# The last quarter of a feed-forward part in two pieces, the squares and one load on ScalarE, and a new order of the work

**Profile.** The page is one execution under the profiler, slowest core; times in us unless marked ns, Lnnn a source line. Parts: engine busy times, 40 slices in busy tenths (PEclk is TensorE's granted clock), DMA queues, the critical chain, the costliest instruction groups (busy, mean ns, idle before and its releaser), DMA issues.

```text
span 147.8 us, 3202 instructions; the slowest of 8 cores (144.8 to 147.8 us)
## 1 busy us (share of the span) xinstructions
PE 130.6 (88%) x1272; PEld 94.4 (64%) x1272; DVE 96.4 (65%) x177; ACT 75.6 (51%) x99; POOL 50.3 (34%) x80
## 2 busy tenths in 40 slices
PE   5055969999899999999998999999999999999690
PEld 1043848777667566766655666678676867888570
DVE  0458633698989778879778997737542158385723
ACT  7693144341114773179964557684897934405030
POOL 5138300100069661453041007494448060124110
PEclk9999999999999999999999999999999999999999
DMA  3999269690000699132000000000000001000111
GB/s 129 186 263 335 84 226 250 204 320 0 4 9 1 138 364 333 34 135 78 2 13 0 4 0 0 4 6 2 4 0 4 0 0 71 7 0 0 71 71 71
DMA packets 9582, 12.66 MB, mean 86 GB/s; under 512 B 856, under 2 KB 7136, under 8 KB 9440
## 3 DMA queue, kind: packets, MB, share of 16 engines
q1 hardware_dynamic: 9568, 12.46, 27.5%
HBM read 4.98 MB, written 1.05 MB: 41 GB/s over the span
## 4 chain that ended last, share of the span: by engine, by line
PE 76%; DVE 7%; DMA 6%; ACT 4%; issue 3%; SPq 2%; DVEq 0%; ACTq 0%
PE ring L539 18%; PE ring L432 12%; PE pv_bank L514 11%; PE ring L457 9%; PE ring L494 8%; DMA qk_sb<-k_w 6%; PE ring L563 5%; DVE rmax L773 3%; PE ring L523 3%; PE ring L469 2%; PE pv_bank L380 2%; PE ring L531 2%; ACT PT L635 1%; DVE rmax L765 1%; SPq L299 1%
## 5 line engine op out<-in xcount | busy, mean ns | idle before, releaser
L635 ACT ACTIVATE PT<-ring 128x1024 f32<-128x1024 f32 x40 | 39.4, 1027 | 11.9 <-PE ring L494 11.6
L773 DVE TENSOR_REDUCE rmax<-ring 128x2 f32<-128x768 f32 (+1 forms) x32 | 33.6, 1086 | 5.0 <-PE ring L469 4.7
L932 POOL TENSOR_SCALAR_AFFINE_SELECT PT<-PT 128x512 f32<-128x512 f32 (+1 forms) x24 | 18.8, 790 | 19.1 <-ACT PT L635 19.1
L457 PE MATMUL ring<-Ks,Qs 64*128 64x256 f32 (+3 forms) x128 | 20.9, 379 | 1.5 <-DVE rmax L765 0.4
L432 PE MATMUL ring<-hT,qk_sb 128*128 128x256 f32 x64 | 18.3, 444 | 2.7 <-DMA qk_sb<-k_w 1.6
L514 PE MATMUL pv_bank<-PT,Va 128*32 128x256 f32 (+1 forms) x384 | 20.0, 347 | 0.1
L494 PE MATMUL ring<-Qs,Ks 64*128 64x256 f32 (+1 forms) x192 | 18.8, 304 | 0.6 <-DVE rmax L773 0.4
L432 PEld LDWEIGHTS ring<-hT,qk_sb 128*128 128x128 f32 x64 | 13.8, 224 | 6.2 <-ACT hT L601 3.6
L938 POOL TENSOR_TENSOR rs<-nw,powers 128x2 f32<-128x2 f32 x8 | 5.8, 723 | 32.0 <-DVE nw L707 32.0
L494 PEld LDWEIGHTS ring<-Qs,Ks 64*128 64x128 f32 x192 | 13.2, 186 | 5.1 <-issue 2.7
L765 DVE TENSOR_REDUCE rmax<-ring 128x6 f32<-128x768 f32 x16 | 14.7, 951 | 1.4 <-PE ring L469 1.3
(11 more groups left out here) (82 smaller groups left out, 174.8 us busy)
## 6 DMA issues: line engine op xcount, KB each, us to landing
Ks<-post_area SPq DMA_DIRECT2D x12, 256.0 KB, 2.7
Qs<-post_area SPq DMA_DIRECT2D x12, 256.0 KB, 3.9
xin<-x SPq DMA_DIRECT2D x4, 256.0 KB, 7.2
late_sb<-late_w SPq DMA_DIRECT2D x4, 256.0 KB, 5.2
gated_w<-mod_w SPq DMA_DIRECT2D x1, 1024.0 KB, 11.4
out<-post_area SPq DMA_DIRECT2D x4, 256.0 KB, 2.0
mod_sb<-mod_w SPq DMA_DIRECT2D x1, 512.0 KB, 6.1
gate_sb<-gate_rows SPq DMA_DIRECT2D x2, 256.0 KB, 4.6
```

The source lines that it names most:

```text
L457: mm(ring[:, banks[par], at:at + w], Qs[b][rows, n, q * P:(q + 1) * P], Ks[b][rows, n, 0:w], start=(at == 0), stop=False, skip_group_check ...
L635: fn(PT[:, k % PT_PAIRS, :, :], pair(("score", s, o, v)), ACT.Exp, scale=SCALE).then_inc(taken["act"], 1)
L773: v.tensor_reduce(out=rmax[:, s, qh, n:H:PAIRS], in_=banks[:, :, 0:(qh + 3) * P], axis=AX.X, op=ALU.max)\
L932: g_.affine_select(out=part, in_=part, compare_op=ALU.is_ge, fill=0.0, base=0, pattern=[[0, 2], [0, heads], [1, P]], channel_multiplier=-1 ...
```

**Starting point.**

| | before |
|---|---|
| time, median of 3 runs | 149.3 us (149.0 to 149.76) |
| the profiled execution's own time | 149.57 us |
| its span (slowest core) | 147.8 us (cores: 144.8 to 147.8) |
| TensorE (PE) busy | 130.6 us, 88% |
| VectorE (DVE) busy | 96.4 us, 65% |
| ScalarE (ACT) busy | 75.6 us, 51% |
| GpSimd (POOL) busy | 50.3 us, 34% |
| the chain that ended last | PE 76%, DVE 7%, DMA 6%, ACT 4%, issue 3% |
| granted TensorE clock | 1.0 of full speed in every slice |

**Reference program.**

```python
mod = (_silu(c) @ wmod).reshape(16, 6, 1, 256)
sa, ca, ga, sb, cb, gb = (mod[:, n] for n in range(6))
ga = (2 * (ga >= 0) - 1) * jnp.maximum(jnp.abs(ga), 0.25)      # gb alike
h = _layernorm(x) * (1 + ca) + sa
x = x + ga * causal_attention(h, in_proj_weight, out_proj_weight)
h = _layernorm(x) * (1 + cb) + sb
h_prev = h moved by one token, zero in front
xr, xk = mu_r * h + (1 - mu_r) * h_prev, mu_k * h + (1 - mu_k) * h_prev
x = x + gb * (sigmoid(xr @ W_r.T) * (square(relu(xk @ W_k.T)) @ W_v.T))
```

**Modification.**

- The feed-forward part of the last stage, with its output product, is done in two chunks of 128 tokens: five chunks 0 to 4 stand where four stages stood, and the steps `attn_t`, `out_proj`, `stats2`, `norm2`, `xn2_t`, `mix`, `key`, `rec`, `value` and `finish` go by chunks. A chunk of 128 tokens has operations of half the columns.
- The square of the relu is ScalarE's, right behind the relu. It was GpSimd's for stages 0 and 1 and VectorE's for 2 and 3.
- The first modulation weights (512 KB) are loaded from ScalarE's DMA queue as its first instruction. They were SyncE's second load.
- There is a path for norms on ScalarE, but NORMS_ON_ACT is empty, so that VectorE still does all of them. Semaphores of several steps are split into one for each.
- The list of steps is new: the loads, the 14 `warm` steps, the projections and values, the maxima, scores and the steps of the end all stand elsewhere.

```diff
@@ -16,11 +16,15 @@
 JQ = T // 2
 ROWS = 4 * D
 STAGES = 2 * B
+CHUNKS = ((0, 0, 2), (1, 0, 2), (2, 0, 2), (3, 0, 1), (3, 1, 1))
+LAST = len(CHUNKS) - 1
 MAX_STEPS = (8, 16)
 SCORE_STEPS = (3, 7)
 PT_PAIRS = 10
 BANKS = 7
-DVE_MIX = (2, 3)
+DVE_MIX = (2, 3, 4)
+NORMS = STAGES + len(CHUNKS)
+NORMS_ON_ACT = ()
 QUARTER = P // 4
 HP = P // 2
 SCALE = 1.0 / D ** 0.5
...
 SCHEDULE = """
-load 0; load 5; load 4; stats1 0 0; load 1; warm 0; fill 1 0; warm 1; load 9; warm 2; norm1 0 0; silu; load 7; warm 3;
-stats1 0 1; load 3; mod 0; mod_t 0; load 2; fill 0 0; fill 1 1; load 8; load 11; stats1 1 0; load 6; norm1 0 1;
-xn_t 0 0; stack 0 1 0; warm 4; proj 0 1 0; norm1 1 0; stack 0 0 0; proj 0 0 0; warm 5; xn_t 0 1; proj 0 0 1; xn_t 1 0;
-stats1 1 1; proj 0 1 1; proj 1 0 0; warm 6; max 0 0-1; norm1 1 1; max 0 2; proj 1 1 0; warm 7; xn_t 1 1; mod 1;
-load 13; max 0 3-5; load 10; values 0 1; max 0 6-7; max 1 0; stack 0 1 1; max 1 1; values 0 0; max 1 2; stack 0 0 1;
-max_t 0; gate; gate_load; warm 8; max 1 3-5; proj 1 0 1; fill 0 1; max 1 6-7; score 0 0 0; warm 9; values 1 0;
-stack 1 0 0; max 1 8; score 0 0 1; max 1 9; warm 10-11; stack 1 1 0; score 0 0 2; warm 12; max 1 10; score 0 1 0;
-warm 13; score 0 1 1; mask 0 0; max 1 11; stack 1 0 1; pv 0 0 0; score 0 1 2; max 1 12-13; pv 0 0 1; max 1 14-15;
-values 1 1; max 2 0; load 12; max_t 1; mask 0 1; fold 0; max 2 1-2; pv 0 1 0; proj 1 1 1; max 2 3; score 1 0 0;
-max 2 4; pv 0 1 1; score 1 0 1; max 2 5; score 1 0 2; head_t 0 0; max 2 6; stack 1 1 1; score 1 0 3-4; head_t 0 1;
-max 2 7; mask 1 0; score 1 0 5; max 3 0; attn_t 0; score 1 0 6; max 3 1; score 1 1 0; max_t 2; max 3 2-3; mask 1 1;
-score 1 1 1; pv 1 0 0; score 1 1 2; max 3 4-5; pv 1 0 1; max 3 6; score 1 1 3; max 3 7; score 1 1 4; max 3 8-10;
-score 1 1 5; out_proj 0; score 1 1 6; max 3 11; mod_t 1; score 2 0 0; stats2 0; max 3 12; mask 2 0; pv 1 1 0;
-max 3 13; score 2 0 1; mask 2 1; score 2 0 2; norm2 0; pv 1 1 1; score 2 1 0; max 3 14; pv 2 0 0; head_t 1 0;
-score 2 1 1-2; max 3 15; head_t 1 1; fold 1; pv 2 0 1; max_t 3; mix 0; xn2_t 0; attn_t 1; pv 2 1 0-1; out_proj 1;
-score 3 0 0; mask 3 0; score 3 0 1; head_t 2 0; key 0; score 3 0 2; head_t 2 1; score 3 0 3; stats2 1; attn_t 2;
-square 0; score 3 0 4-6; out_proj 2; score 3 1 0-2; pv 3 0 0-1; stats2 2; score 3 1 3; mask 3 1; norm2 1-2;
-score 3 1 4-5; rec 0; score 3 1 6; xn2_t 1; value 0; pv 3 1 0; mix 1; finish 0; pv 3 1 1; xn2_t 2; head_t 3 0-1;
-rec 1; square 1; attn_t 3; mix 2; key 1; out_proj 3; stats2 3; norm2 3; square 2; finish 1; key 2; value 1; rec 2;
-xn2_t 3; mix 3; value 2; key 3; rec 3; square 3; value 3; finish 2-3
+silu; load 4; mod 0; warm 0; stats1 0 0; norm1 0 0; mod_t 0; warm 1-4; fill 1 0; warm 5-6; stats1 0 1; warm 7-8;
+load 0; xn_t 0 0; stats1 1 0; warm 9; norm1 0 1; load 7; fill 0 0; load 1-2; warm 10; proj 0 1 0; norm1 1 0; load 9;
+stats1 1 1; load 8; load 3; load 6; values 0 0; xn_t 0 1; proj 0 0 0-1; norm1 1 1; stack 0 1 0; xn_t 1 0; proj 0 1 1;
+proj 1 1 0; values 1 0; max 0 0-1; xn_t 1 1; max 0 2; stack 0 0 0; max 0 3-4; stack 0 1 1; mod 1; max 0 5; fill 1 1;
+max 0 6; stack 0 0 1; max 0 7; stack 1 1 0; proj 1 0 0; warm 11; max 1 0; fill 0 1; max 1 1; max_t 0; proj 1 0 1;
+max 1 2-3; proj 1 1 1; max 1 4-5; values 0 1; max 1 6; mask 0 0; stack 1 1 1; score 0 0 0; stack 1 0 0; max 1 7-8;
+warm 12; score 0 0 1; stack 1 0 1; max 1 9; gate; max 1 10; score 0 0 2; max 1 11; mask 0 1; load 13; mask 1 0;
+warm 13; mod_t 1; max 1 12; score 0 1 0; max 1 13; pv 0 0 0; max 1 14-15; score 0 1 1; pv 0 0 1; max 2 0; score 0 1 2;
+max 2 1; max_t 1; max 2 2; load 11; mask 1 1; max 2 3-4; pv 0 1 0; max 2 5-6; pv 0 1 1; score 1 0 0; max 2 7;
+score 1 0 1-2; load 10; max 3 0; score 1 0 3; head_t 0 0; score 1 0 4; max 3 1-2; fold 0; gate_load; values 1 1;
+max 3 3; score 1 0 5-6; head_t 0 1; max 3 4; score 1 1 0; max 3 5; max_t 2; score 1 1 1-2; max 3 6; pv 1 0 0;
+max 3 7-9; pv 1 0 1; max 3 10; score 1 1 3; max 3 11; attn_t 0; score 1 1 4-6; out_proj 0; fold 1; max 3 12-14;
+pv 1 1 0; stats2 0; score 2 0 0-1; load 12; max 3 15; mask 2 0; pv 1 1 1; max_t 3; mask 2 1; score 2 0 2; norm2 0;
+score 2 1 0-1; head_t 1 0; xn2_t 0; head_t 1 1; mix 0; score 2 1 2; mask 3 0; pv 2 0 0-1; score 3 0 0; attn_t 1;
+mask 3 1; score 3 0 1-3; out_proj 1; stats2 1; score 3 0 4-5; norm2 1; score 3 0 6; pv 2 1 0-1; score 3 1 0-2;
+pv 3 0 0-1; head_t 2 0-1; score 3 1 3-4; xn2_t 1; attn_t 2; key 0; score 3 1 5-6; mix 1; rec 0; out_proj 2; stats2 2;
+finish 0; pv 3 1 0-1; xn2_t 2; norm2 2; rec 1; head_t 3 0-1; value 0; mix 2; attn_t 3-4; key 1; out_proj 3-4;
+stats2 3-4; key 2; norm2 3; value 1; finish 1; norm2 4; mix 3; xn2_t 3; mix 4; finish 2; rec 2; xn2_t 4; value 2;
+key 3; rec 3; key 4; value 3; rec 4; finish 3; value 4; finish 4
 """
 
 
...
+        def chunk(c):
+
+            s, t0, nt = CHUNKS[c]
+            b, j = divmod(s, 2)
+            return b, slice(2 * j + t0, 2 * j + t0 + nt), slice(t0, t0 + nt), slice(t0 * P, (t0 + nt) * P), j * JQ + t0 * P, nt * P
+
+        def tiles_of(m):
+            return 2 if m < STAGES else CHUNKS[m - STAGES][2]
+
+        def last_user(c):
+
+            return c - 1 - CHUNKS[c][1]
+
+        def difference(e, eng, c):
+
+            cols, at, n = chunk(c)[3:]
+            by, k = PLAN[("xn2_t", c)][2]
+            e.wait_ge(taken[by], k)
             e.wait_ge(h2_zero, 1)
-            if s == 0:
-                for n in range(STAGES):
+            if c == 0:
+                for k in range(STAGES):
                     for which in range(2):
-                        e.wait_ge(stack_loaded[n][which], STACK)
+                        e.wait_ge(stack_loaded[k][which], STACK)
             else:
 
-                e.wait_ge(mixed, 2 * s)
-            eng.tensor_tensor(dif, h2[:, :, 1 + at:1 + at + JQ], h2[:, :, at:at + JQ], ALU.subtract)\
-                .then_inc(diff_done, 1)
-
-        def squares(e, eng, s):
-
-            by, n = PLAN[("key", s)][2]
-            e.wait_ge(taken[by], n)
-            eng.tensor_tensor(ka, ka, ka, ALU.mult).then_inc(squared, 1)
+                e.wait_ge(mixed, 2 * (last_user(c) + 1))
+            eng.tensor_tensor(dif[:, :, cols], h2[:, :, 1 + at:1 + at + n], h2[:, :, at:at + n], ALU.subtract)\
+                .then_inc(diff_done[c], 1)
 
         @block.sync
         def _(sp):
...
-                elif what == 5:
-                    sp.dma_start(mod1_sb[:, :, :], mod1_w).then_inc(mod1_loaded, 16)
...
+            def key(c):
+                cols, _, n = chunk(c)[3:]
+                bankt = free_bank(("key", c))
+                pe.wait_ge(mixed, 2 * c + 1)
                 for co in range(EC):
-                    for c in range(EC):
-                        last = mm(bankt[:, co * JQ:(co + 1) * JQ], k_sb[:, c, co * P:(co + 1) * P], xk[:, c, :],
-                                  start=(c == 0), stop=(c == EC - 1))
+                    for e in range(EC):
+                        last = mm(bankt[:, co * n:(co + 1) * n], k_sb[:, e, co * P:(co + 1) * P], xk[:, e, cols],
+                                  start=(e == 0), stop=(e == EC - 1))
                 last.then_inc(filled, 1)
 
-            def rec(s):
-                bankt = free_bank(("rec", s))
-                pe.wait_ge(mixed, 2 * s + 2)
-                token_product(bankt, xr, r_sb).then_inc(filled, 1)
-
-            def value(s):
-                bankt = free_bank(("value", s))
-                pe.wait_ge(squared, s + 1)
-                pe.wait_ge(gates_folded, 2 * (s // 2) + 2)
-                token_product(bankt, ka, cg_sb[:, s // 2, :, :]).then_inc(filled, 1)
+            def rec(c):
+                bankt = free_bank(("rec", c))
+                pe.wait_ge(mixed, 2 * c + 2)
+                token_product(bankt, xr[:, :, chunk(c)[3]], r_sb).then_inc(filled, 1)
+
+            def value(c):
+                b, _, _, cols, _, _ = chunk(c)
+                bankt = free_bank(("value", c))
+                pe.wait_ge(squared[c], 1)
+                pe.wait_ge(gates_folded, 2 * b + 2)
+                token_product(bankt, ka[:, :, cols], cg_sb[:, b, :, :]).then_inc(filled, 1)
 
...
 
+
+            act.dma_start(mod1_sb[:, :, :], mod1_w).then_inc(mod1_loaded, 16)
 
...
-            def key(s):
-                bankt, took = full_bank("key", s)
-                if s > 0:
-                    act.wait_ge(filled, PLAN[("value", s - 1)][1])
-                fn(ka.rearrange("p c q -> p (c q)"), bankt[:, :], ACT.Relu).then_inc(took, 1)
-
-            def rec(s):
-                bankt, took = full_bank("rec", s)
-                if s >= 2:
-                    act.wait_ge(out_stored[s % 2], 16 * (s // 2))
-                fn(y[s % 2].rearrange("p t e -> p (t e)"), bankt[:, :], ACT.Tanh, scale=0.5).then_inc(took, 1)
+            def key(c):
+                cols, _, n = chunk(c)[3:]
+                bankt, took = full_bank("key", c)
+                if c > 0:
+                    act.wait_ge(filled, PLAN[("value", last_user(c))][1])
```

(164 more changed lines are left out.)

102 lines of the change are left out of this document (44 added, 58 removed).

**Forecast.** It took TensorE to set the time. Gains of 2.7 us (start), 1.3 (fewer late warm matmuls) and 2.0 (end) made 6.0, less 1.5 for the middle: 144.8 us, range 142.0 to 148.2.

**Outcome.** New time over old: 0.9636, so faster.

| | before | after |
|---|---|---|
| time, median | 149.22 us (149.0 to 149.76, 4 runs) | 143.5 us (143.23 to 145.22, 4 runs) |
| ratio | | 0.9636, 95% interval 0.9556 to 0.9716 |
| the profiled execution's own time | 149.57 us | 143.38 us |
| its span, slowest core | 147.8 us | 141.6 us |
| its spans, all cores | 144.8 to 147.8 us | 140.1 to 141.6 us |

On a second chip the same two kernels gave a ratio of 0.9593 (0.9563 to 0.9624). The change takes 5.4 to 6.1 us away. Times and ratios leave out executions in which two cores of one die ran at a granted clock of 0.81 to 0.83 throughout (157 to 165 us), and those more than 1.5% above the fastest of the same kernel.

The account below looks back on a forecast made before the run.

Parts of the forecast that it names:

- TensorE sets the time, so TensorE time taken away counts: Whole kernel: TensorE, busy 15.56 of 16.7 us from 13.3 to 30 us, sets the time; its work and end waits count.
- The first products run at full pace, 3.1 us less: Start: ten early warm matmuls bring the first sixteen projection matmuls from 6.75 us to full pace, 3.62 us; 3.1 us less.
- The first projection starts 0.4 us later, because VectorE takes the modulation product ahead of the first norm: Start: VectorE's modulation product before the first norm delays the first projection by perhaps 0.4 us, leaving 2.7 us net.
- Six warm matmuls fewer behind the first projection, 1.3 us: Behind the first projection: three warm matmuls in place of nine, about 0.2 us each in steady flow, put at 1.3 us.
- The last quarter in two pieces, 2.0 us: End: the other half's work covers the 1.27 us mix wait, and two last VectorE operations of 0.69 us halve; 2.0 us.
- The middle gives back 1.5 us, as waits for the row maxima: Middle: VectorE, busy 17.03 of 20 us, has little room, so some gain returns as row-maxima waits; 1.5 us taken off.
- The other side, 150.5 us by waits for maxima, banks or the folding: TensorE waits for VectorE, free banks, late weights or GpSimd's folding, 7 us or more; about 150.5 us; slower 0.11.

**Why the prediction was right, and which sizes were off.**

The forecast was 144.8 us, in a range of 142.0 to 148.2, with 0.81 for faster; the kernel takes 143.5 us, 5.7 less than before. The main cause is that TensorE does its first products at full pace, because warm matmuls (products of zeros, thrown away) fill its waits ahead of them: with those ten steps alone taken out of the new kernel it took 146.4 us, ratio 0.981 in place of 0.964, so they carry 2.6 to 2.9 of the 5.7 us. The rest is the new order of the work behind the first projection (about 1.2 us), the last quarter in pieces (1.15 us), and fewer warm matmuls early on and a somewhat earlier start.

Point by point:

- *TensorE sets the time, so TensorE time taken away counts.* Right for the kernel before, whose chain of waits is TensorE for 76%. In the new kernel VectorE holds 30% of that chain, and is busy 37.9 of the 40 us from 30 to 70, so there the rule is only half true.
- *The first products run at full pace, 3.1 us less.* The mechanism is right: the first eight took 1.99 us, and 3.78 us again with the early warm steps out. The size was read from the slowest core. On the eight cores of the old kernel the first sixteen took 5.24 to 6.75 us, 6.13 in the median, against 3.7 at full pace: 2.4 us. With the early warm steps out of the new kernel the way from the first projection to the end was 2.3 us longer, and all of it already stood at the first row-maximum step (15.5 us behind the first projection against 13.15).
- *The first projection starts 0.4 us later, because VectorE takes the modulation product ahead of the first norm.* This step failed, in the wait that it took for the limit. VectorE did end the first norm later, at 10.65 us where it ended at 6.44 on the slowest core, but this moved the transposes behind it little: in the median of the cores they start at 10.1 us in both kernels. In the old kernel the first projection then waited for the key weights, on six of the eight cores and for 1.04 to 1.73 us; this load was issued at 4.69 us on the slowest core and landed 8.5 us later. In the new kernel it is issued at 3.66 us, two cores still wait for it (0.84 and 0.89 us), and the transposes take 0.64 us in place of 1.06. The first projection starts at 12.0 us in the median of the cores on one chip and 12.4 on another, against 12.7 before, which is 0.3 to 0.75 us of gain. That size is uncertain: two variants with the same start had it at 12.9 and 13.3 us.
- *Six warm matmuls fewer behind the first projection, 1.3 us.* This term was too large (and six at about 0.2 us make 1.2). With the new start and the new end around the old order, the kernel came to its first row-maximum step 2.8 us sooner behind the first projection than the old kernel (11.1 against 13.9), 2.4 of it the pace: about 0.4 us can be the two warm matmuls that had stood there. That kernel ended 4.05 us ahead of the old one, which leaves 4.05 - 2.8 - 1.15 (the pieces) = 0.1 us for the four warm matmuls behind that step. From 30 to 70 us TensorE's busy time in it was 38.5 us where it had been 39.0, in the median of the cores, which fits warm matmuls that had filled waits. Taking out the six alone was not tried.
- *The last quarter in two pieces, 2.0 us.* The term was mis-sized: 1.15 us. With one chunk again and the new order kept, the kernel took 129.6 us behind the first projection (129.5 to 129.8 on seven of the eight cores) against 128.45 (128.4 to 128.7). The wait of 1.3 us for the mix did not return: in this order it is gone without the pieces, to which the forecast had put it down. Of the 1.15 us, 2 x (0.69 - 0.42) = 0.54 us is the two last operations; the rest was not taken apart.
- *The middle gives back 1.5 us, as waits for the row maxima.* This step failed, in its sign. The old order entered earlier gave back next to nothing, as the 2.8 + 1.15 = 3.95 us above became 4.05 us at the end. The new order gains: with the old order put back behind the first projection (loads, norms and output products among it), all else kept, the kernel was slower by 1.5 us (1.8 by the medians, 145.48 against 143.7), 1.2 of it behind the first projection. The new order puts value products into a wait of 1.16 us for ScalarE, ahead of the first maxima: two more products, 3.46 us of work, were done there for 2.0 us of time, and that lead of 1.4 us is about all of the gain. It also keeps VectorE at work for 37.7 to 37.9 of the 40 us from 30 to 70, where it had 34.1 to 34.5 in the old kernel and 33.3 to 34.0 with the old order put back. VectorE had the room that the forecast denied it.
- *The other side, 150.5 us by waits for maxima, banks or the folding.* It did not come. On the slowest core 1.1 us of TensorE's waits are for the longer row maxima, and none for the folding.

Behind the first projection the medians of the cores add up: 2.4 (pace) + 0.4 (early warm steps fewer) + 1.15 (the pieces) + 1.2 (the order) = 5.15 of 133.65 - 128.45 = 5.2 us; the start adds 0.3 to 0.75. The terms were measured in different kernels, so the sum is a check and no proof. The squares on ScalarE and the load from ScalarE's queue were not tried alone. The terms were too large by 0.7, 0.9 and 0.85 us, the deduction of 1.5 us should have been a gain of 1.2, and the start a gain in place of a loss of 0.4: so the errors nearly cancel, and the time ended 1.3 us under the forecast. That it came so close is in part luck; what held is that the early warm matmuls bring the first products to full pace, the largest term.

The Trainium skill, in "TensorE: Matmul & The Clock Gate", section "Part 1: The HAM clock gate (the "warmup" mystery)", says that the engine's clock is gated to half by default and that activity releases it. The traces agree: the warm matmuls take 0.43 us each at first, and four transposes behind eight of them take 0.64 us in place of 1.06.

**What to carry to other kernels.**

Compare equal products at the start and later in the trace: where the first take twice as long, put throwaway matmuls into the waits right ahead of them, and let no long wait follow. Load the smallest data that a chain begins with first: as the first load the small parameters landed after 4.1 us, as the third after 5.8, and the first modulation product started at 5.3 us in the median where it had started at 7.9. But look in the trace for the load that the first long product itself waits for: here it was the key weights, so those 2.6 us did not reach the first projection. Before summing gains on the engine that sets the time, look at all cores and not the slowest alone: the slow products cost 3.1 us there and 2.4 in the median.

**What the runs showed of the hardware that was not expected.**

- Warm matmuls at the wrong place cost. In the kernel with the old order and its warm steps moved to the front, twelve of them ran from 1.26 to about 6 us, followed by 4.94 us without work on one core. There the granted clock was 0.55 at 8 to 10 us and 0.50 from there to 14 us, and the eight cores' mean clocks were 0.975 to 0.988, where the kernel after had 0.996 to 1.0. The Trainium skill, in "TensorE: Matmul & The Clock Gate", section "HAM oscillation — how this bites in real kernels", describes how a wait for data between bursts sends the engine back to the slow state; one core of the kernel with its last stage in one chunk agrees, with a wait of 2.02 us for weights and a clock of 0.59 and 0.56 behind it. That core took 1.6 us longer to the end than the others. Waits of 1.55 us for the same weights, on two cores of the kernel after on the second chip, left the eight products behind them at full pace (1.97 us).
- The row of the granted clock read 1.00 over the first 30 us of the kernel before, while its first sixteen products ran at 0.42 us each. In that stretch the durations showed the pace, and the clock's row did not.
- The first modulation weights landed 5.2 us after their issue from ScalarE's queue, and 6.1 us from SyncE's, but the kernel with ScalarE's queue and the old order of the other loads had 7.5 us and the latest start of all, 14.7 us. The Trainium skill, in "Trainium Kernel Development and Optimization", section "Key Constraints", says that all queues share the same 16 DMA engines and that another queue saves only issue time; these numbers fit that: another queue alone did not make the load land sooner.
